# Rotary rows from one projection each, with part of VectorE's row work done by ScalarE, in a two-layer transformer kernel

## The diff under test

Each rotary chunk of the pairs after the first is projected once. The weight rows are ordered so that partner rows stand next to each other. DVE multiplies the product by sine into SBUF (`RA`), two DMAs exchange neighbouring rows (`RSW`), DVE multiplies the product in PSUM by cosine one slot later, and three slots later subtracts the exchanged rows. These products have a PSUM bank of their own, and the other works share a ring of three. The slots of the rotary work, and of the transfers that stack the rows for a pair, are set anew. ACT now copies the transposed row maxima, between its two exponentials of a slot, and multiplies the outputs by the reciprocal sums in four instructions of 64 columns, behind its exponentials of the slot; DVE keeps the reciprocal. The weights hold 1,152 columns in place of 1,536.

```diff
 NT = S // P
 UNITS = sum((4 * c + 4) // 2 for c in range(NCH))
 LAG = 3
-WORK_BANKS, FIRST_WORK_BANKS = 4, 3
-HIGH_LAG = 2
-WB = P + HD
-WCOLS = PAIRS * WB
+WORK_BANKS, RING_BANKS = 4, 3
...
+SWAP_LAG = 3
+HIGH_LAG = SWAP_LAG + 1
+FIRST_COLS = 2 * P
+WCOLS = (PAIRS + 1) * P
 PBUF = 4
 RB_BUFS = 4
 MSHIFT = 2048.0
...
 TOTAL = PAIRS * SLOTS
 FIRST_TRANSPOSES = TOTAL - 1 + TURN_LAG
-ROPE_SLOTS = (0, 3, 9, 13, 15, 19, 21, 23)
+FIRST_ROPE_SLOTS = (0, 4, 8, 12, 15, 18, 21, 24)
+ROPE_SLOTS = (-6, -1, 4, 8, 12, 16, 20, 24)
+ROPE_AT = {pair * SLOTS + at: (k, pair + 1) for pair in range(PAIRS - 1)
+           for k, at in enumerate(ROPE_SLOTS if pair else FIRST_ROPE_SLOTS)}
+STACK_SLOTS = (17, 29, 34, 38)
+HALF_THROUGH = max(u for u, (c, k) in enumerate(UNIT) if k < S // P // 2) + 1
 ROPE_PARTS = ((0, 0), (0, 1), (1, 0), (1, 1), (0, 2), (0, 3), (1, 2), (1, 3))
 HALF_STACKED, HALF_STACKED_LOW = 64, 32
 CHUNK_MAXED = {max(p for p, (t, _, _) in enumerate(PIECES) if t // 4 == c): c for c in range(NCH)}
...
 def rope_of_slot(w, lag):
 
-    ahead, at = divmod(w - lag, SLOTS)
-    if w < lag or at not in ROPE_SLOTS or ahead + 1 >= PAIRS:
-        return None
-    return ROPE_SLOTS.index(at), ahead + 1
+    return ROPE_AT.get(w - lag)
 
 
...
-    for swapped in range(2):
-        if rope_of_slot(w, swapped):
-            k, pair = rope_of_slot(w, swapped)
-            second.append(("rope", 2 * k + swapped, 2 * pair))
+    if rope_of_slot(w, 0):
+        k, pair = rope_of_slot(w, 0)
+        second.append(("rope", k, 2 * pair))
     for n, (lag, kind) in enumerate(((TURN_LAG, "turn"), (OUT_LAG, "out"))):
         e, u = divmod(w - lag, UNITS)
         if 0 <= e < H and e % 2 and u in CHUNK_END and (e > 1 or CHUNK_END[u] == NCH - 1):
...
 ALL_WORKS = [(kind, a, 0, n) for n, (kind, a) in enumerate(PROLOGUE)]
 ALL_WORKS += [use for places in WORKS for place in places for use in place]
-RING = [0] + [1 + (len(PROLOGUE) + j) % FIRST_WORK_BANKS for j in range(FIRST_WORK_BANKS)]
 FFN_ADDED, _seen = {}, 0
 for _places in WORKS:
     for _kind, _a, _e, _ in _places[0] + _places[1]:
         if _kind == "out":
             FFN_ADDED[_e // 2 * NCH + _a + 1] = _seen
         _seen += _kind == "ffn"
-BANKS = [1 + n % FIRST_WORK_BANKS if n < len(PROLOGUE) else RING[(n - len(PROLOGUE)) % WORK_BANKS]
-         for *_, n in ALL_WORKS]
+BANKS, _ring = [], 0
+for _kind, _a, _e, _ in ALL_WORKS:
+    if _kind == "rope" and _e:
+        BANKS.append(0)
+    else:
+        BANKS.append(1 + _ring % RING_BANKS)
+        _ring += 1
 SCORES_AFTER = (12, 16, 20)
 
 
...
         SIN = sb("SIN", [P, S])
 
         WQ = sb("WQ", [P, WCOLS])
-        WQH = sb("WQH", [P, PAIRS * 2 * P], F16)
-        WQL = sb("WQL", [P, PAIRS * 2 * P], F16)
-        WKH = sb("WKH", [P, PAIRS * 2 * P], F16)
-        WKL = sb("WKL", [P, PAIRS * 2 * P], F16)
+        RA = sb("RA", [P, CH])
+        RSW = sb("RSW", [P, CH])
+        WQH = sb("WQH", [P, WCOLS], F16)
+        WQL = sb("WQL", [P, WCOLS], F16)
+        WKH = sb("WKH", [P, WCOLS], F16)
+        WKL = sb("WKL", [P, WCOLS], F16)
         GGH = sb("GGH", [P, PAIRS * D], F16)
         GGL = sb("GGL", [P, PAIRS * D], BF16)
         MA = sb("MA", [P, mats.shape[1]])
...
-                return rope_product, e // 2 * (2 * ROPES) + a + 1
+                return (rope_summed, (e // 2 - 1) * ROPES + a + 1) if e else (rope_product, a + 1)
             if kind == "max":
                 return piece_done, e * MAXES + a + 1
             if kind == "mrow":
...
-                    sp.wait_ge(scores_ready, 2 * ((pair_ - 1) * SLOTS + (slot + 1) * UNITS))
+                    sp.wait_ge(scores_ready, 2 * ((pair_ - 1) * SLOTS + slot * UNITS + (UNITS if half else HALF_THROUGH)))
                 rows_ = slice(HD * slot, HD * slot + HD)
                 sp.dma_start(QS[0:HD, slot, cs], SG[rows_, 0, cs]).then_inc(stacked[slot][half], 16)
                 for low in range(2):
...
             mrow(0, 2)
 
-            for i in range(PAIRS):
-                more = i + 1 < PAIRS
-                mrow(2 * i, 3)
-                mrow(2 * i + 1, 0)
-                mrow(2 * i + 1, 1)
-                if more:
-                    stack(i + 1, 0, 0)
-                mrow(2 * i + 1, 2)
-                mrow(2 * i + 1, 3)
-                if more:
-                    stack(i + 1, 0, 1)
-                    mrow(2 * i + 2, 0)
-                    mrow(2 * i + 2, 1)
-                    stack(i + 1, 1, 0)
-                    mrow(2 * i + 2, 2)
-                    stack(i + 1, 1, 1)
+            def exchange(k, pair_):
+
+                m = (pair_ - 1) * ROPES + k
+                sp.wait_ge(rope_halves, m + 1)
+                for row in range(2):
+                    sp.dma_start(RSW[row:P:2, :], RA[1 - row:P:2, :]).then_inc(halves_exchanged, 16)
+
+            def slot(w):
+
+                first, second = WORKS[w]
+                for kind, a, e, _ in second:
+                    if kind == "mrow":
+                        mrow(e, a)
+                    elif kind == "rope":
+                        exchange(a, e // 2)
+                pair_, at = divmod(w, SLOTS)
+                if pair_ + 1 < PAIRS and at in STACK_SLOTS:
+                    stack(pair_ + 1, *divmod(STACK_SLOTS.index(at), 2))
+
+            for w in range(TOTAL):
+                slot(w)
 
             for n in range(CYCLES * NCH):
                 c = n % NCH
...
 
                 def w(t):
-                    at = (2 * block_ + swapped) * P
+                    at = (block_ + 1 if block_ else swapped) * P
                     return t[:, at:at + P]
                 if kind == 0:
                     pe.matmul(bank, w(WQH), XH[:, cs], start=True, stop=False)
...
                         pe.wait_ge(w_low, 2)
-                    rope(*ROPE_PARTS[a // 2], n, e // 2, a % 2)
+                    rope(*ROPE_PARTS[a], n, e // 2)
                 elif kind == "mrow":
                     mrow(a, n, e)
                 elif kind == "max":
...
 
                 v.wait_ge(unit_summed, units + PBUF)
                 o = OO[:, c % 2, :].rearrange("p (t n) -> p t n", n=P)
+                if chunks >= 2:
+                    v.wait_ge(normed, chunks - 1)
                 v.reciprocal(RL[:, c % 2, :], o[:, :, L]).then_inc(rl_ready, 1)
-                v.wait_ge(rl_ready, chunks + 1)
-                v.tensor_tensor(ON[:, 4 * c:4 * c + 4, e % 2, :], o[:, :, 0:L],
-                                RL[:, c % 2, :].unsqueeze(2).to_broadcast([P, 4, L]), ALU.mult).then_inc(normed, 1)
 
             def turn_lows(c, n, done):
                 v.wait_ge(turn_high, done)
...
                                        in1=X[:, 4 * c:4 * c + 4, :].rearrange("p t d -> p (t d)") if first else a,
                                        op0=ALU.mult, op1=ALU.add).then_inc(acc_ready, 1)
 
-            def rotate(c, k, pair_, swapped, bank, rb=RB):
-
-                cs, m = slice(c * CH, (c + 1) * CH), pair_ * ROPES + k
-                n = 2 * m + swapped
+            def rotate_first(c, k, swapped, bank):
+
+                cs, n = slice(c * CH, (c + 1) * CH), 2 * k + swapped
                 v.wait_ge(rope_ready, n + 1)
                 if n < 2 * NCH:
                     v.wait_ge(t_in[k // 2], 32)
                 if swapped:
                     v.tensor_tensor(WK[:, bank, :], WK[:, bank, :], SIN[:, cs], ALU.mult).then_inc(rope_swapped, 1)
-                    v.wait_ge(rope_swapped, m + 1)
+                    v.wait_ge(rope_swapped, k + 1)
                     v.wait_ge(rope_product, n)
-                    v.tensor_tensor(rb[:, k % RB_BUFS, :], WK[:, bank, :], rb[:, k % RB_BUFS, :], ALU.add)\
+                    v.tensor_tensor(RB0[:, k % RB_BUFS, :], WK[:, bank, :], RB0[:, k % RB_BUFS, :], ALU.add)\
                         .then_inc(rope_product, 1)
                 else:
-                    if m >= RB_BUFS:
-                        v.wait_ge(low_ready, m - (RB_BUFS - 1))
-                    v.tensor_tensor(rb[:, k % RB_BUFS, :], WK[:, bank, :], COS[:, cs], ALU.mult).then_inc(rope_product, 1)
+                    if k >= RB_BUFS:
+                        v.wait_ge(low_ready, k - (RB_BUFS - 1))
+                    v.tensor_tensor(RB0[:, k % RB_BUFS, :], WK[:, bank, :], COS[:, cs], ALU.mult).then_inc(rope_product, 1)
+
+            def rotate(k, pair_, bank):
+
+                c, m = ROPE_PARTS[k][1], (pair_ - 1) * ROPES + k
+                v.wait_ge(rope_ready, 2 * ROPES + m + 1)
+                v.tensor_tensor(RA[:, :], WK[:, bank, :], SIN[:, c * CH:(c + 1) * CH], ALU.mult).then_inc(rope_halves, 1)
+
+            def times_cosine(k, pair_, bank):
+
+                c, m = ROPE_PARTS[k][1], (pair_ - 1) * ROPES + k
+                v.wait_ge(rope_halves, m + 1)
+                v.tensor_tensor(WK[:, bank, :], WK[:, bank, :], COS[:, c * CH:(c + 1) * CH], ALU.mult)\
+                    .then_inc(rope_scaled, 1)
+
+            def add_halves(k, pair_, bank):
+
```

(93 more changed lines are left out.)

## What the kernel has to compute

```python
q = einsum('bsd,qd->bsq', x, wq)           # 16 heads x 64
kv_latent = einsum('bsd,ld->bsl', x, w_kv_down)
k = einsum('bsl,ql->bsq', kv_latent, w_k_up)
v = einsum('bsl,ql->bsq', kv_latent, w_v_up)
q = q * cos + rotate_half(q) * sin
k = k * cos + rotate_half(k) * sin
scores = einsum('bhsd,bhtd->bhst', q, k) / sqrt(64) + causal
out = einsum('bhst,bhtd->bhsd', softmax(scores), v)
return einsum('bsq,dq->bsd', out, wo)
```

## Where the time went without the edit

| | before |
|---|---|
| median of 3 runs | 804.57 us (804.47 to 805.87) |
| the profiled execution | 804.16 us, span 802.4 us |
| PE busy | 760.3 us (95%) |
| DVE busy | 663.1 us (83%) |
| POOL busy | 618.6 us (77%) |
| ACT busy | 493.7 us (62%) |

### Its profile

One profiled execution on the slowest core, in us unless ns is written; L12 is line 12 of the kernel. 1 busy time (PEld: TensorE's weight loads), 2 busy tenths in 40 slices (PEclk: granted clock), 3 DMA queues, 4 the chain that ended last, 5 costly groups with the idle time before them and its releaser, 6 DMA issues.

```text
span 802.4 us, 24533 instructions
## 1 busy us (share of the span) xinstructions
PE 760.3 (95%) x9962; PEld 503.7 (63%) x9962; DVE 663.1 (83%) x1620; ACT 493.7 (62%) x857; POOL 618.6 (77%) x521
## 2 busy tenths in 40 slices
PE   4678999999999999999999999999999999999877
PEld 2334666766676667666776667666766667676534
DVE  7959898888988899888878897989888987774684
ACT  6755666566666667566656665666656566666654
POOL 1176989789987989798878988798979988988200
PEclk9959999999999999999999999999999999999999
DMA  8351011301031011301120102201130113000224
GB/s 247 88 123 36 2 41 42 81 2 42 9 72 44 6 37 42 80 2 42 42 63 19 41 2 57 66 3 41 42 81 3 41 41 81 2 3 2 55 52 105
DMA packets 25808, 37.70 MB, mean 47 GB/s; under 512 B 5472, under 2 KB 11232, under 8 KB 25696
## 3 DMA queue, kind: packets, MB, share of 16 engines
q1 hardware_dynamic: 25696, 36.13, 18.8%
HBM read 6.69 MB, written 1.05 MB: 10 GB/s over the span
## 4 chain that ended last, share of the span: by engine, by line
PE 70%; DVE 20%; issue 5%; ACT 4%; POOL 1%; DMA 0%; ACTq 0%; DVEq 0%; POOLq 0%
PE ST L614 12%; PE ST L615 12%; PE WK L592 11%; PE OO L634 7%; PE OO L636 7%; PE OO L632 7%; DVE MP L1102 5%; DVE WK L1098 2%; DVE WK L1151 2%; DVE XN L1154 2%; DVE XN L1159 1%; PE ST L618 1%; PE WK L644 1%; PE WK L580 1%; PE WK L582 1%
## 5 line engine op out<-in xcount | busy, mean ns | idle before, releaser
L1404 ACT ACTIVATE PR<-ST,SX 128x512 f32<-128x512 f32 (+3 forms) x640 | 378.3, 620 | 207.3 <-PE ST L615 129.2
L1593 POOL TENSOR_TENSOR PL<-PR 128x1024 f16<-128x1024 f32 x192 | 362.4, 1896 | 66.7 <-ACT PR L1404 66.0
L1102 DVE TENSOR_REDUCE MP<-WK 128x1 f32<-128x512 f32 x384 | 259.9, 685 | 63.1 <-PE WK L592 61.4
L632 PE MATMUL OO<-LS,PR 128*128 128x65 f16 x2176 | 230.6, 192 | 0.4 <-POOL PL L1598 0.2
L634 PE MATMUL OO<-LS,PR 128*128 128x64 f16 x2176 | 230.2, 193 | 0.0
L636 PE MATMUL OO<-LS,PL 128*128 128x65 f16 x2176 | 229.7, 192 | 0.0
L614 PE MATMUL ST<-QS,KK 128*128 128x512 f16 (+3 forms) x640 | 222.4, 348 | 2.2 <-ACT PR L1404 0.3
L592 PE MATMUL WK<-KK,QS 128*128 128x512 f16 (+3 forms) x640 | 222.6, 351 | 1.8 <-DVE MP L1102 1.1
L615 PE MATMUL ST<-QM,KL 65*128 65x512 f16 (+3 forms) x640 | 223.5, 349 | 0.0
L632 PEld LDWEIGHTS OO<-LS,PR 128*128 128x128 bf16 x2176 | 201.7, 97 | 27.7 <-POOL PL L1598 0.6
L634 PEld LDWEIGHTS OO<-LS,PR 128*128 128x128 bf16 x2176 | 200.1, 97 | 23.1
(11 more groups left out here) (257 smaller groups left out, 886.8 us busy)
## 6 DMA issues: line engine op xcount, KB each, us to landing
KK<-SG SPq DMA_DIRECT2D x62, 128.0 KB, 2.4
QS<-SG SPq DMA_DIRECT2D x60, 128.0 KB, 2.3
QM<-SG SPq DMA_DIRECT2D x30, 128.0 KB, 2.4
KL<-SG SPq DMA_DIRECT2D x30, 128.0 KB, 2.3
SG<-COS SPq DMA_DIRECT2D x16, 128.0 KB, 2.3
X<-x SPq DMA_DIRECT2D x4, 256.0 KB, 4.2
COS<-cosT SPq DMA_DIRECT2D x2, 512.0 KB, 7.0
SIN<-sinT SPq DMA_DIRECT2D x2, 512.0 KB, 10.7
```

What stands on the lines that cost most here:

```text
L632: pe.matmul(o, PH[:, b, j, ts], LS[:, k0 + j, 0:L + 1], start=(k0 + j + t == 0), stop=False, skip_group_check=True)
L1102: v.tensor_reduce(best, WK[:, bank_of(n), 0:w], AX.X, ALU.max).then_inc(piece_done, 1)
L1404: act.activation(PR[:, g % PBUF, j, n0:CH], ST[:, scores_bank(g, j), n0:CH], ACT.Exp, scale=SX[:, min(g // (2 * UNITS), 1):min(g // (2 * U ...
L1593: pool.tensor_tensor(PL[:, b, :, :], PR[:, b, :, :], PH[:, b, :, :], ALU.subtract).then_inc(low_probs, 2)
```

## A guess before measuring

The prediction took PE's own list to bound the attention and summed 804.6 - 30 - 3 + 31 + 3 - 5 to about 800 us; its strongest way to the other side, turns waiting 1.6 us each, gave about 814 us.

## Timing with the edit

Change in run time: -0.41%.

| | before | after |
|---|---|---|
| median of 6 runs each, same chip | 805.22 us (803.77 to 807.05) | 801.89 us (801.34 to 802.97) |
| ratio | | 0.9959, 95% interval 0.9942 to 0.9975 |
| span of the profiled execution | 802.4 us | 800.1 us |

A forecast was written before the change was run, and what follows sets the result against it.

The forecast's parts named there:

- The two large terms: On PE: 140 matmuls leave, about 30 us off; waits for ACT's outputs at 28 turns, about 31 us on.
- the small terms: Weight columns 3 us off; POOL and DVE's ring 3 us on; ACT's rotary copies at most 5 us off.
- PE bounds the attention, and 140 matmuls leave it: 30 us: In the attention, PE's list is the limit; dropping 56 chunks' swapped projection counts in full, about 30 us off.
- At 28 turns PE waits about 1.1 us for ScalarE: 31 us: At the turns, outputs come 1.0 to 1.2 us later behind ACT's exponential; PE waits, about 31 us on.
- Fewer weight columns, 3 us: Ahead of the attention, fewer weight columns to scale and round give perhaps 3 us, an estimate.
- GpSimd 1 or 2 us, VectorE in a ring of three banks as much: 3 us: In the shorter pairs, POOL's unchanged work and DVE's three-bank ring may each add 1 or 2 us; 3 summed.
- ScalarE's rotary copies take away small waits, 5 us at most: In the rotary work, ACT's copies come a slot after their sum, removing small waits, 5 us at most.

## Looking back

### Why the prediction was right in its direction, and which of its terms were off

The forecast was about 800 us (its terms add up to 800.6); the kernel took 801.9. The two large terms hold. That the sum came so near is partly luck: the small terms were off by up to 3 us, to both sides, and one of them got its size from another cause than the one given. A turn is here PE's transposing of a chunk of outputs, once they are multiplied by their reciprocal sums.

- **PE bounds the attention, and 140 matmuls leave it: 30 us.** Right. PE runs 140 matmuls fewer, and one holds it 0.22 us. Of them 123, 26.6 us, left the stretch of the six middle pairs. With the turns one slot later this stretch is 27.0 us shorter than before, so the matmuls count in full; with the outputs multiplied on VectorE again it is 23.1 us shorter. With all work of ScalarE taken back and the single projection alone left in, the kernel took 782.3 us beside 806.1 before.
- **At 28 turns PE waits about 1.1 us for ScalarE: 31 us.** Right, and the main cause of the outcome: the kernel gave most of its gain back because the four multiplications stand behind ScalarE's second exponential while PE, which runs its list in order, already stands at the transposes that need them. The 28 turns start 27.7 us later in sum behind the matmul before them, 0.99 us each; the four multiplications take 0.92 us together, where 1.0 to 1.2 had been estimated. Taking them back to VectorE gave 781.3 us beside 806.1 before; putting only them into the kernel before made it 22.8 us slower; and leaving them where they are while the transposes move back by one slot gave 778.2 us, the fastest of all. So it is the order of the two, not ScalarE's load, that cost the gain.
- **Fewer weight columns, 3 us.** The first product with the values comes 3.8 us earlier (64.2 us for 68.0); in that stretch other things changed as well, so the cause of each microsecond is not separated.
- **GpSimd 1 or 2 us, VectorE in a ring of three banks as much: 3 us.** This term was too small, and the larger part wasn't named. PE's matmuls with the low probabilities, GpSimd's product, show no idle time ahead of them. The first pair, however, takes 3.3 us longer than before, though 17 matmuls, 3.7 us, left it and its one wait at a turn adds only 1.4 us: 5.6 us are lost. The forecast left out the bank that the rotary products have to themselves: the last five projections of the first pair stand three slots apart, as far as the subtraction that frees the bank, and PE waits for it four times, 3.1 us in all. VectorE's ring shows one wait of 2.3 us, for a maximum behind a long step of VectorE, and then PE's clock is at 0.58 for 4.1 us, worth some 1.7 us by an estimate (0.42 of 4.1). Together that is more than the 5.6 us; all three are read from the timeline, and no run undoes them.
- **ScalarE's rotary copies take away small waits, 5 us at most.** This step failed, though some 4 us did come off. ScalarE waited 42.1 us for VectorE's sums ahead of these copies, and after the change only 3.8 us, for a transfer; but that is idle time of ScalarE and not of PE. With the new copies and the multiplications on VectorE, the stretch from the fourth turn to the last is 22.9 us shorter than before, where 26.6 us of matmuls left and the turns start 2.0 us later in sum behind the matmuls before them: no gain from the copies shows. With the copies as before and the multiplications alone moved to ScalarE, the stretch is 21.5 us longer, though its turns start 25.4 us later in sum: there 4.0 us came off. So what came off goes with the multiplications' move, not with the copies; by which waits stays open.
- **Not foreseen:** the stages behind the last turn took 1.6 us more. With the multiplications back on VectorE they take 53.9 us, as before, but with all of ScalarE's work taken back 57.2 us. In that kernel the granted clock of PE's work falls twice behind the last turn, the second time to 0.72 over 6 us, worth some 1.7 us by an estimate (0.28 of 6); before the change, and after it, it falls there once. So the clock doesn't explain the 1.6 us, and their cause stays open.

In sum, from the spans: 30.2 us of matmuls and 3.8 at the start came off; 28.6 at the turns (the last one, with 0.9, included), 5.6 in the first pair and 1.6 at the end came on; a remainder of 4.1, the one told of with the copies, came off, which leaves 2.3 us.

### What to carry to other kernels

When a step moves to an engine that has idle time, look not at its load but at the place in its list: what must end before it there, and where the engine that needs the result will be standing by then. Where the consumer is the bounding engine and runs in order, move its use back by as much as the result comes later; here one slot turned a gain of 0.4% into one of 3.5%. A buffer of its own that is freed as late as the next use of it comes is a wait in each round, so compare the spacing of the uses with the time until it is free.

### What the runs showed of the hardware that was not expected

Four short ScalarE instructions in a row cost less than four times one. The multiplication of 128x64 has a mean of 322 ns (256 of them), yet four together take 0.92 us, as they start 0.20 us apart:

```profile
L1425 ACT ACTIVATE ON<-OO,RL 128x64 f32<-128x64 f32 x256 | 59.1, 322 | 1.5 <-DVE RL L1128 1.5
```

The Trainium skill, "ScalarE: Activation LUTs", section "What ACT_TABLE_LOAD costs", gives for an instruction with immediate operands 186 ns and 0.833 ns for each column, some 93 ns for a pointer operand, and an overlap of some 93 ns between neighbours. By that page an estimate for one is 332 ns, and the trace shows 322; for four it is 1.05 us, and the trace shows less, 0.92, as neighbours overlap here by some 126 ns.

Behind one wait of 2.3 us PE's clock fell. At 136.13 and 136.51 two matmuls of 512 columns start 0.38 us apart, where 0.22 is usual, and the granted clock is 0.58 from 135.9 to 140.0, a mix of 1.2 and 2.4 GHz, and 1.00 from 140 to 145. The waits of about a microsecond at the turns left it at 1.00. The length of one wait doesn't settle it: in the kernel before, the wait at the last turn is 1.2 us, and the clock is 0.72 from 748 to 754.
